# The low halves of the reciprocals and the tie products on GpSimd, routing read from PSUM, and new program orders

## What was changed

The low halves of the reciprocals (RL) move from VectorE to GpSimd, as one operation over all 128 partitions for both column halves, and then the high halves are copied by ScalarE (RH, from the float16 tile) over one half of the partitions of each column half. The first two routing steps read the logits in PSUM; ScalarE copies the logits to SBUF afterwards, and the ring slot is free after that copy. The two products with the tie ranks (RF) move from VectorE to GpSimd, and VectorE's routing has 13 steps in place of 16. The whole ORDER table has new times for all engines; of it only the kinds that change engine, and those around them, are shown.

```diff
@@ ORDER @@
 "tensor":
...
-        "RP": [12.37, 12.93, 15.77, 17.12, 19.33, 20.15, 21.35],
+        "RP": [11.17, 11.48, 14.02, 15.28, 18.56, 19.66, 21.37],
...
 "vector":
...
-        "RC": [11.40, 15.88],
-        "RL": [11.97, 16.76],
+        "RC": [10.55, 15.95],
-        "RT": [33.23, 33.69, 33.72, 34.21, 35.17, 35.67, 35.95],
+        "RT": [32.95, 33.61, 33.76, 34.63, 35.45, 35.91],
...
 "scalar":
...
-        "RC": [11.14, 15.92],
-        "RT": [22.20, 22.42, 26.84, 27.57, 29.95, 35.88, 35.94],
+        "RC": [12.75, 19.42],
+        "RH": [13.25, 20.19],
+        "LG": [34.83],
+        "RT": [37.76],
...
 "gpsimd":
...
-        "RP": [12.84, 15.28, 15.78, 16.42, 17.76, 18.46, 21.18],
+        "RP": [20.36, 21.80, 23.22, 26.00, 26.75, 27.35, 28.06],
+        "RL": [19.34, 24.68],
+        "RF": [40.46, 40.76],
...
@@ -389,6 +392,8 @@
         centered = sem("centered")
         squared = sem("squared")
         route_step = sem("route_step")
+        logits_kept = sem("logits_kept")
+        hot_ranked = sem("hot_ranked")
         ratio_made = sem("ratio_made")
         gate_step = sem("gate_step")
         gate_made = sem("gate_made")
@@ -403,7 +408,7 @@
 
 
         READ = {"K": (k_made, 14), "R": (qr_made, 7), "RP": (r_copied, 7), "Q": (q_made, 14), "G": (g_made, 2),
-                "LG": (route_step, 16), "F": (prod_made, 7), "XC": (xc_made[0], 1), "ZT": (zlow_made[0], 2), "ZU": (zlow_made[1], 2),
+                "LG": (logits_kept, 1), "F": (prod_made, 7), "XC": (xc_made[0], 1), "ZT": (zlow_made[0], 2), "ZU": (zlow_made[1], 2),
                 "XT": (xres_made, 2), "CV": (t1_made, 2), "DN": (dcs_made, 2), "SU": (den_made, 2),
                 "NM": (numer_made, 7), "T2": (t2_made, 4)}
 
@@ -708,9 +713,11 @@
                     act.wait_ge(recip_made, m.at(2, n + 1))
                     wait(act, qr_made, m.at(7, -3 if n == 0 else 0))
                     act.activation(r_high[:, :], den[:, 0:HALFW], ACT.Copy).then_inc(rhigh_made, 1)
+                elif kind == "RH":
+                    act.wait_ge(r_made, m.at(2, n + 1))
                     for c in range(2):
-                        last = act.activation(rs[0:64, n, HALFW * c:HALFW * (c + 1)], den[64 * c:64 * c + 64, 0:HALFW],
-                                              ACT.Copy)
+                        last = act.activation(rs[64 - 64 * c:128 - 64 * c, n, HALFW * c:HALFW * (c + 1)],
+                                              r_high[64 * c:64 * c + 64, :], ACT.Copy)
                     last.then_inc(r_rows_made, 1)
                 elif kind == "RP":
                     act.wait_ge(ring_full, no + 1)
@@ -737,8 +744,11 @@
                 elif kind == "TB":
                     act.wait_ge(t1_made, m.at(2, 2))
                     act.activation(t1b[:, :], t1[:, m.par, :], ACT.Identity, bias=dense_b).then_inc(t1b_made, 1)
-                elif kind == "RT" and n == 5:
-                    act.wait_ge(route_step, m.at(16, 13))
+                elif kind == "LG":
+                    act.wait_ge(route_step, m.at(13, 2))
+                    act.activation(route[:, 0, :], o[0:PT, 0, 0:SLOTS * EXPERTS], ACT.Copy).then_inc(logits_kept, 1)
+                elif kind == "RT":
+                    act.wait_ge(route_step, m.at(13, 10))
                     act.activation(rmax[:, 3, :], rmax[:, 2, :], ACT.Exp).then_inc(ratio_made, 1)
 
             walk(act, "scalar", step)
@@ -798,10 +808,20 @@
                                             t2[:, m.par, C * a:C * (a + w)].rearrange("p (s c) -> p s c", c=C),
                                             mean2[:, a:a + w].unsqueeze(2).to_broadcast([PT, w, C]), ALU.subtract)\
                         .then_inc(centered, 1)
+                elif kind == "RL":
+                    pool.wait_ge(rhigh_made, m.at(2, n + 1))
+                    both = [128, 2, HALFW]
+                    nc.gpsimd.tensor_tensor(rs[:, n, :].rearrange("p (c t) -> p c t", c=2),
+                                            den[:, 0:HALFW].unsqueeze(1).to_broadcast(both),
+                                            r_high[:, :].unsqueeze(1).to_broadcast(both), ALU.subtract).then_inc(r_made, 1)
+                elif kind == "RF":
+                    pool.wait_ge(route_step, m.at(13, 2 if n == 0 else 7))
+                    hot = route[:, 1 + n, :]
+                    nc.gpsimd.tensor_tensor(hot, hot, first[:, :], ALU.mult).then_inc(hot_ranked, 1)
                 elif kind == "GT":
                     shape = [PT, SLOTS, EXPERTS]
                     hot1, hot2 = (route[:, k, :].rearrange("p (s e) -> p s e", e=EXPERTS) for k in (1, 2))
-                    pool.wait_ge(route_step, m.at(16, 16))
+                    pool.wait_ge(route_step, m.at(13, 13))
                     wait(pool, prod_made, m.at(7))
                     nc.gpsimd.tensor_tensor(hot1, hot1, rmax[:, 5, :].unsqueeze(2).to_broadcast(shape), ALU.mult)\
                         .then_inc(gate_step, 1)
@@ -971,13 +991,6 @@
                 elif kind == "RC":
                     dve.wait_ge(den_made, m.at(2, n + 1))
                     v.reciprocal(den[:, 0:HALFW], den[:, 0:HALFW]).then_inc(recip_made, 1)
-                elif kind == "RL":
-                    dve.wait_ge(rhigh_made, m.at(2, n + 1))
-                    for c in range(2):
-                        q = slice(64 * c, 64 * c + 64)
-                        last = v.tensor_tensor(rs[64:128, n, HALFW * c:HALFW * (c + 1)], den[q, 0:HALFW], r_high[q, :],
-                                               ALU.subtract)
-                    last.then_inc(r_made, 1)
                 elif kind == "R":
                     dve.wait_ge(ring_full, no + 1)
                     v.tensor_tensor(qbuf[:, 0:2, n, :], o[:, :, 0:HW4], qbuf[:, 0:2, n, :], ALU.mult)\
@@ -988,10 +1001,7 @@
                     wait(dve, t2_made, m.at(4, (n - 4) // 2 + 1 if n >= 4 else 0))
                     v.tensor_tensor(pbuf[:, n % 4, :, :].rearrange("p a t -> p (a t)"), o[:, 0:2 * PT],
                                     tabn[:, n, :], ALU.mult).then_inc(numer_made, 1)
-                elif kind == "LG":
-                    dve.wait_ge(ring_full, no + 1)
-                    v.tensor_copy(route[:, 0, :], o[0:PT, 0, 0:SLOTS * EXPERTS]).then_inc(route_step, 1)
-                elif kind == "RT":
+                elif kind in ("LG", "RT"):
                     shape = [PT, SLOTS, EXPERTS]
 
                     def grid(a):
@@ -1004,37 +1014,40 @@
                     top1, top2, diff, ratio, w1, w2 = (rmax[:, k, :] for k in range(6))
 
                     def after(k):
-                        dve.wait_ge(route_step, m.at(16, k))
-
-                    if n == 0:
+                        dve.wait_ge(route_step, m.at(13, k))
+
+                    if kind == "LG":
+                        src = grid(o[0:PT, 0, 0:SLOTS * EXPERTS])
+                        dve.wait_ge(ring_full, no + 1)
                         wait(dve, gate_made, m.at(1))
-                    if n in (0, 3):
-                        top, src, hot, w, k = (top1, logits, hot1, w1, 1) if n == 0 else (top2, rest, hot2, w2, 7)
-                        after(k)
-                        v.tensor_reduce(top, grid(src), AX_X, ALU.max).then_inc(route_step, 1)
-                        after(k + 1)
-                        v.tensor_tensor(grid(hot), grid(src), spread(top), ALU.is_equal).then_inc(route_step, 1)
-                    elif n in (1, 4):
-                        hot, w, k = (hot1, w1, 3) if n == 1 else (hot2, w2, 9)
-                        after(k)
-                        v.tensor_tensor(hot, hot, first[:, :], ALU.mult).then_inc(route_step, 1)
-                        after(k + 1)
+                        v.tensor_reduce(top1, src, AX_X, ALU.max).then_inc(route_step, 1)
+                        after(1)
+                        v.tensor_tensor(grid(hot1), src, spread(top1), ALU.is_equal).then_inc(route_step, 1)
+                    elif n in (0, 3):
+                        hot, w = (hot1, w1) if n == 0 else (hot2, w2)
+                        dve.wait_ge(hot_ranked, m.at(2, 1 if n == 0 else 2))
                         v.tensor_reduce(w, grid(hot), AX_X, ALU.max).then_inc(route_step, 1)
+                    elif n == 1:
+                        after(3)
+                        v.tensor_tensor(grid(hot1), grid(hot1), spread(w1), ALU.is_equal).then_inc(route_step, 1)
+                        dve.wait_ge(logits_kept, m.at(1, 1))
+                        after(4)
+                        v.scalar_tensor_tensor(rest, hot1, -3.0e38, logits, ALU.mult, ALU.add).then_inc(route_step, 1)
                     elif n == 2:
                         after(5)
-                        v.tensor_tensor(grid(hot1), grid(hot1), spread(w1), ALU.is_equal).then_inc(route_step, 1)
+                        v.tensor_reduce(top2, grid(rest), AX_X, ALU.max).then_inc(route_step, 1)
                         after(6)
```

(30 more changed lines are left out.)

## The computation

```python
q = jax.nn.elu(q) + 1.0
k = jax.nn.elu(k) + 1.0
q_cos, q_sin = (q * cos, q * sin)
k_cos, k_sin = (k * cos, k * sin)
qkv = einsum('bshx,bhxz->bshz', q_cos, kv_cos) + einsum('bshx,bhxz->bshz', q_sin, kv_sin)
denom = 1.0 / (einsum('bshd,bhd->bsh', q_cos, k_cos.sum(axis=1))
               + einsum('bshd,bhd->bsh', q_sin, k_sin.sum(axis=1)) + 1e-05)
o = qkv * denom[..., None]
t = t + o.reshape(b, s, h * d) @ dense_w.T + dense_b
...
router_probs = jax.nn.softmax(x @ router_w + router_b, axis=-1)
top_p, top_i = jax.lax.top_k(router_probs, 2)
top_p = top_p / jnp.sum(top_p, axis=-1, keepdims=True)
expert_out = jnp.einsum('bnd,edc->bnec', x, expert_w) + expert_b
t = t + einsum('bnk,bnkc->bnc', top_p, take_along_axis(expert_out, top_i[..., None], axis=2))
```

## Where the time went without the edit

| what | before |
|---|---|
| time, median of 3 runs | 2512.27 us (2511.83 to 2513.58) |
| profiled execution: own time, span | 2511.5 us, 2509.7 us |
| TensorE busy | 2271.0 us, 90% |
| VectorE busy | 2175.7 us, 87% |
| ScalarE busy | 1560.4 us, 62% |
| GpSimd busy | 1745.9 us, 70% |
| chain that ended last, by engine | PE 60%, DVE 23%, issue 9%, POOL 3%, ACT 2% |
| granted TensorE clock, mean of the core | 0.964 |
| granted clock from 400 to 2200 us | 1.00 in every stretch of 300 us |
| one period (logit matmuls of one image to those of the next) | 1007.25 to 1078.45 us |

### Its profile

How to read it: one execution, slowest core, us unless ns; L and a number is a source line. 1 busy time by engine, 2 the same in 40 slices (tenths; PEclk the granted TensorE clock), 3 DMA queues, 4 the chain that set the end, 5 groups by cost and what they waited for, 6 DMA issues and landing times.

```text
span 2509.7 us, 45423 instructions
## 1 busy us (share of the span) xinstructions
PE 2271.0 (90%) x15908; PEld 1106.9 (44%) x15908; DVE 2175.7 (87%) x2949; ACT 1560.4 (62%) x2757; POOL 1745.9 (70%) x1425
## 2 busy tenths in 40 slices
PE   4379999999999999999999999999999999999961
PEld 4224444444444444444444444444444444444441
DVE  5358999999999999999999999999999999999962
ACT  0157666667666666667666666676666666676620
POOL 0414577777777787787777777777777877777675
PEclk8579999999999999999999999999999999999985
DMA  8321111222222112122221111222211111211001
GB/s 221 97 36 21 33 33 32 37 36 43 43 43 38 35 33 36 33 43 43 43 43 33 33 34 35 38 43 43 43 36 34 33 37 34 43 37 34 20 20 26
DMA packets 284863, 105.31 MB, mean 42 GB/s; under 512 B 246032, under 2 KB 279680, under 8 KB 284512
## 3 DMA queue, kind: packets, MB, share of 16 engines
q1 hardware_dynamic: 284640, 102.41, 20.7%
HBM read 31.19 MB, written 12.85 MB: 18 GB/s over the span
## 4 chain that ended last, share of the span: by engine, by line
PE 60%; DVE 23%; issue 9%; POOL 3%; ACT 2%; DMA 2%; SPq 1%; POOLq 0%; DVEq 0%; ACTq 0%
PE ps L555 12%; PE ps L606 10%; PE ps L546 7%; DVE qbuf L961 6%; PE ps L580 6%; PE ps L597 5%; PE ps L571 4%; DVE kbuf L955 4%; PE ps L631 3%; DVE prod L1045 2%; DVE rs L978 2%; DVE qbuf L983 2%; PE ps L530 2%; PE ps L537 2%; PE ps L625 2%
## 5 line engine op out<-in xcount | busy, mean ns | idle before, releaser
L792 POOL TENSOR_TENSOR qbuf<-spread_r,qbuf 128x896 f32<-128x896 f32 x224 | 468.7, 2093 | 335.0 <-ACT spread_r L718 335.0
L683 ACT ACTIVATE ebuf<-ps,small 112x1024 f32<-112x1024 f32 x448 | 499.5, 1115 | 306.4 <-PE ps L546 254.9
L955 DVE SCALAR_TENSOR_TENSOR kbuf<-ps,ebuf 112x1024 f32<-112x1024 f32 x448 | 544.1, 1214 | 78.6 <-ACT ebuf L683 70.4
L688 ACT ACTIVATE ebuf<-ps,small 128x896 f32<-128x896 f32 x448 | 451.8, 1008 | 207.5 <-PE ps L571 149.7
L961 DVE SCALAR_TENSOR_TENSOR qbuf<-ps,ebuf 128x896 f32<-128x896 f32 x448 | 484.8, 1082 | 15.8 <-ACT ebuf L688 14.5
L555 PE MATMUL ps<-kbuf,xcs 112*64 112x512 f32 x1792 | 482.4, 617 | 6.3 <-DVE kbuf L955 6.2
L606 PE MATMUL ps<-qbuf,gmat 128*64 128x224 f32 x3584 | 387.8, 358 | 2.6 <-DVE pbuf L989 2.4
L775 POOL TENSOR_TENSOR rstd<-varr,power 112x28 f32<-112x28 f32 x64 | 307.3, 4802 | 74.9 <-DVE varr L940 71.4
L546 PE MATMUL ps<-wk,z 128*112 128x512 f16 x896 | 284.0, 399 | 54.4 <-DVE qbuf L961 33.6
L606 PEld LDWEIGHTS ps<-qbuf,gmat 128*64 128x64 f32 x3584 | 240.5, 137 | 155.6 <-issue 77.2
L1045 DVE TENSOR_TENSOR prod<-ps,gate 112x1024 f32<-112x1024 f32 x224 | 272.5, 1217 | 22.1 <-POOL ffn L827 12.0
(11 more groups left out here) (129 smaller groups left out, 3087.1 us busy)
## 6 DMA issues: line engine op xcount, KB each, us to landing
z<-zhl SPq DMA_DIRECT2D x1024, 49.0 KB, 1.9
qbuf<-in_x SPq DMA_DIRECT2D x8, 1568.0 KB, 9.1
xt<-in_x SPq DMA_DIRECT2D x256, 49.0 KB
out<-ffn SPq DMA_DIRECT2D x256, 49.0 KB
shifted<-nat SPq DMA_DIRECT2D x128, 52.6 KB, 5.1
qbuf<-in_sel SPq DMA_DIRECT2D x1, 1024.0 KB, 13.0
tabn<-in_tabnc SPq DMA_DIRECT2D x1, 784.0 KB, 12.7
p<-in_p2c SPq DMA_DIRECT2D x1, 528.0 KB, 9.5
```

Source lines behind the costliest of these rows:

```text
L683: act.activation(ebuf[0:PT, 0, :].rearrange("p (a b) -> p a b", a=2), o[0:PT, :, :], ACT.Exp, bias=minus_one[0:PT, :]).then_inc(kexp_made, 1)
L688: act.activation(ebuf[:, 1, 0:2 * G * PT].rearrange("p (a b) -> p a b", a=2), o[:, :, 0:G * PT], ACT.Exp, bias=minus_one).then_inc(qexp_ma ...
L792: nc.gpsimd.tensor_tensor(qbuf[:, 2:4, n, :], spread_r[:, :, :], qbuf[:, 2:4, n, :], ALU.mult)\
L955: v.scalar_tensor_tensor(kbuf[:, n % 2, :].rearrange("p (a b) -> p a b", a=2), o[0:PT, :, :], 1.0, ebuf[0:PT, 0, :].rearrange("p (a b) -> ...
```

## A guess before measuring

TensorE, busy 68.85 of 71.2 us an image, was taken as the bound, interrupted by VectorE. Turning 1.0 of its 2.35 us idle into progress, 32 us in all, gave 2480 us, 2448 to 2514 in 8 cases of 10.

## Timing with the edit

The edit saved 3.5% of the run time.

The kernel took 2425.24 us (median of 4 runs, 2423.25 to 2426.23) against 2512.28 us before (median of 4 runs): a ratio of 0.9652, 95% interval 0.9635 to 0.9668, or 87 us less.

What follows compares the result with a forecast made beforehand.

Steps and rivals of the forecast that it cites:

- TensorE is the bound, VectorE what interrupts it, and VectorE loses 2.79 us an image: Steady period of 71.2 us: TensorE busy 68.85 us, VectorE 66.22 us, falling to some 63.4 us by the moved instructions.
- The gain is bounded by TensorE's idle time, 75 us: TensorE's work stays the same, so at most its idle 2.35 us an image can be gained, 75 us in all.
- if busy TensorE time holds stalls too: TensorE's busy time: the gain can be more than 32 us if it holds stalls; no size given.
- The orders turn a little under half of the idle time into progress, 32 us: New program orders: 1.0 us an image of TensorE's idle time becomes progress, 32 us, giving 2480 us.
- The longer relay of the low halves must be hidden, and GpSimd and ScalarE have room: Low halves: 0.94 us on GpSimd, then two ScalarE copies of 383 ns; GpSimd, busy 54 of 71.2 us, takes about 3 us.
- The way to slower, a queue on GpSimd: Low halves wait behind GpSimd's 4.8 us power operation or expert sums, TensorE stalls, 1 us an image lost: 2544 us; slower 0.17.

## Afterwards

### Why the prediction was wrong

**The main cause of the measured outcome** is that VectorE, busy 66.22 of 71.20 us an image, lost 3.42 us of its busy time, in orders in which most of that shortened the period, from 71.20 to 68.28 us. Most of it is the moved work, 2.79 us. Some 0.83 us is a wait for GpSimd inside one small VectorE instruction, which the new orders removed: with all the moved work back on VectorE in the new orders the instruction took 0.17 us each time, and with the work moved in the old orders every second one took 1.39 us. (The records overlap a little, so the two make 3.42 and not 3.62 us.) With seven short reductions, 2.63 us an image, put on VectorE as idle work in the changed kernel, at places set by hand, 46 of the 87 us were lost again: so much goes with the moved work's time on VectorE. The other 41 us came with the new orders, the new place of the moved work and the wait that is gone, which no run tells apart. With VectorE's share of the work left out in the old orders, only 24 us came: there, half of the variance steps, the small VectorE instructions between a sum and GpSimd's power operation, waited longer instead (1.96 us in place of 1.02).

Five kernels by one period each, all in us from the windows of their traces:

| kernel | VectorE busy | period | TensorE idle | time |
|---|---|---|---|---|
| before | 66.22 | 71.20 | 2.35 | 2512.3 |
| orders before, VectorE's share of the moved work left out | 64.62 | 70.48 | 1.86 | 2486.9 |
| after, with one-input idle work on VectorE | 64.66 | 69.82 | 1.41 | 2471.2 |
| after | 62.80 | 68.28 | 0.21 | 2425.2 |
| after, with two-input idle work on VectorE | 69.90 | 75.20 | 4.80 | 2654.2 |

The second and third rows have the same VectorE busy time and differ in orders and in the place of the moved work: 0.66 us an image, 16 us in all. So VectorE's busy time, waits included, goes with most of the differences, but it is not independent of the orders, since they set how long it waits. A microsecond of VectorE's busy time was worth 0.45 us of period in the old orders (0.72 for 1.60) and 0.83 us in the new ones (1.54 for 1.86). In the last row TensorE also ran slower: the granted clock was 0.97 from 400 to 2200 us, against 1.00 in the first four rows, and its busy time was 70.40 in place of 68.41 us, by which up to some 60 of the 183 us to the third row are the clock's (an estimate, 1.99 us times 32). Its periods vary, from 75.2 to 76.8 us.

Point by point:

- *TensorE is the bound, VectorE what interrupts it, and VectorE loses 2.79 us an image.* The mechanism was right, the size too small: VectorE lost 3.42 us. The missing part is in none of the moved steps. In the kernel before, a 0.17 us variance step ran 590 ns in the mean, since every second one waited for GpSimd's 2.09 us multiplication; after, 175 ns, 0.83 us an image.
- *The gain is bounded by TensorE's idle time, 75 us.* Wrong: 87 us came. Busy time of TensorE fell too, from 68.85 to 68.07 us an image for the same matmuls with nearly the same mean durations, so it was no fixed floor. The prediction named that ("if busy TensorE time holds stalls too") and gave it no room in the sum. These 0.78 us are 25 of the 87 us.
- *The orders turn a little under half of the idle time into progress, 32 us.* This term failed. The period fell by 2.92 us, not by 1.0: 2.14 of the 2.35 us of idle time went, 91%, and 0.78 us of busy time. The term was a guess without a row. A row pointed higher: VectorE held 23% of the old chain, over 500 us, of which the low halves were 2% of the span, and in one stretch VectorE was busy 7.93 of 8 us. That time taken from VectorE there moves all that follows is argued, not shown. What the runs gave was 0.83 us of period for each microsecond of VectorE's busy time in the new orders; in the old orders it was 0.45 us.
- *The longer relay of the low halves must be hidden, and GpSimd and ScalarE have room.* Right. The low halves cost GpSimd 1.04 us (0.94 us forecast) and the two copies 0.39 us each, and none is among the costly entries of the chain after.
- *The way to slower, a queue on GpSimd.* It did not happen in the change, but it is real: with the moved work put by hand into the old orders, the routing waited up to 6.5 us for a tie product and the kernel took 2847.3 us. With all the work put back on VectorE by hand in the new orders it took 2734.8 us, with the low halves alone 2697.3 us; there the low halves waited for GpSimd operations beside them. In these three TensorE's granted clock was 0.93 to 0.95 from 400 to 2200 us, so their times hold a slower TensorE too.

What stays open: how the 41 us that the idle reductions did not take back divide between the orders, the new place of the work and the variance step's wait. The kernels that were to tell them apart had hand-set places and ran into stalls of their own. What the old orders would bring with the variance step kept from waiting was not tried either.

### What to carry to other kernels

Work on VectorE that reads two SBUF tiles cost just its own time here only when GpSimd was idle (0.37 us against up to 2.7 us); moving such work to GpSimd removes the time and the risk of the wait. Before counting what a change takes off an engine, look for instructions there whose mean is several times their least duration: this kernel had one, and it held 0.83 us of VectorE's busy time an image; what that alone was worth in time was not measured. And where each engine has a fixed program order, a move and its orders are one change: a step put by hand into an order made for another division of work cost up to 335 us here against the kernel before, nearly four times what the change gained.

### What the runs showed of the hardware

- VectorE waits for GpSimd inside an instruction, and the profile counts that as busy time. Seven subtractions an image with both inputs in SBUF took 8.0 us; seven reductions with one input, at the same places, 375 ns each, 2.6 us. Between them lie 183 us of the kernel's time, part of it through TensorE's clock.
- The wait ends with GpSimd's operation: of 167 such subtractions from 400 to 2200 us, the 24 that ran with GpSimd idle took 0.37 us, and the 143 others each ended 0.24 to 0.26 us after a GpSimd operation beside them. A low half of 64x224 did the same in three kernels, 0.24 to 0.25 us after.
- A one-input variance step, a tensor_scalar of 112x28 in float32 from SBUF to SBUF, waited in the same way (0.17 us alone, 1.02 and 1.96 us beside a GpSimd multiplication), so one input alone was no protection there.
- Removing work ahead of such a wait only lengthened the wait: with the low halves left out the step went from a mean of 590 to one of 1064 ns.
- A stall can be followed by a lower clock. With the two-input subtractions TensorE stood still for 2.41 us, and 1.5 us after it had started again it had a granted clock of 0.50, its lower level of 1.2 GHz, for 3.4 us; a 112x512 matmul took 806 ns there, and 613 ns in the mean of the changed kernel.
